# Counting edges by adding to cleared cells instead of writing them

## The edit

The scatter of a column of counts gets the operation add: the cell's old content is read and the count is added to it. The ones on the diagonal stay as they were written, so the five VectorE steps that found the cells on the diagonal and raised their counts by one are gone.

```diff
             nc.gpsimd.indirect_dma_start(out=t_cells, out_offset=bass.IndirectOffsetOnAxis(ap=cell[:, c:c + 1], axis=0),
-                                         in_=times_seen[:, c:c + 1], in_offset=None).then_inc(counted.sem, 16)
+                                         in_=times_seen[:, c:c + 1], in_offset=None, compute_op=ALU.add).then_inc(counted.sem, 16)
         seen[0] = min(RUN, seen[0] + many)
-    def count_loops(dve, c0):
-        number, near = stage[:, 0, 0:RUN], stage[:, 1, 0:RUN]
-        nc.vector.tensor_copy(number, cell[:]).then_inc(ch.sem, 1)
-        nc.vector.tensor_scalar(near, number, 1.0 / (CW + 1), ROUND, ALU.mult, ALU.add).then_inc(ch.sem, 1)
-        nc.vector.tensor_scalar(near, near, ROUND, float(CW + 1), ALU.subtract, ALU.mult).then_inc(ch.sem, 1)
-        nc.vector.tensor_tensor(near, near, number, ALU.is_equal).then_inc(ch.sem, 1)
-        nc.vector.tensor_tensor(times_seen[:], times_seen[:], near, ALU.add).then_inc(ch.sem, 1)
...
-                    count_loops(dve, 5 * NL + 6)
...
-        g.chain.passed(5 * NL + 6 + LOOP_STEPS), ...
+        g.chain.passed(5 * NL + 6), ...
```

More of the change, by code:

```diff
@@ L289, in count_edges @@
             nc.gpsimd.indirect_dma_start(out=t_cells, out_offset=bass.IndirectOffsetOnAxis(ap=cell[:, c:c + 1], axis=0),
-                                         in_=times_seen[:, c:c + 1], in_offset=None).then_inc(counted.sem, 16)
+                                         in_=times_seen[:, c:c + 1], in_offset=None, compute_op=ALU.add).then_inc(counted.sem, 16)
         seen[0] = min(RUN, seen[0] + many)
-    LOOP_STEPS = 5
-    ROUND = float(1 << 23)
-    def count_loops(dve, c0):
-        ch = g.chain
-        number, near = stage[:, 0, 0:RUN], stage[:, 1, 0:RUN]
-        dve.wait_ge(g.sorted.sem, g.sorted.at(sorted_by(len(merges)) + COUNT_STEPS))
-        nc.vector.tensor_copy(number, cell[:]).then_inc(ch.sem, 1)
-        dve.wait_ge(ch.sem, ch.at(c0 + 1))
-        nc.vector.tensor_scalar(near, number, 1.0 / (CW + 1), ROUND, ALU.mult, ALU.add).then_inc(ch.sem, 1)
-        dve.wait_ge(ch.sem, ch.at(c0 + 2))
-        nc.vector.tensor_scalar(near, near, ROUND, float(CW + 1), ALU.subtract, ALU.mult).then_inc(ch.sem, 1)
-        dve.wait_ge(ch.sem, ch.at(c0 + 3))
-        nc.vector.tensor_tensor(near, near, number, ALU.is_equal).then_inc(ch.sem, 1)
-        dve.wait_ge(ch.sem, ch.at(c0 + 4))
-        nc.vector.tensor_tensor(times_seen[:], times_seen[:], near, ALU.add).then_inc(ch.sem, 1)
     def write_loops(sp, first, tiles):
@@ L1096, in att_pass @@
             row_in[h].passed(16 * whole)
-        g.chain.passed(5 * NL + 6 + LOOP_STEPS), g.diagonal.passed(16 * LOOP_WRITES), g.added.passed(SETUP + NCH), g.evicted.passed(NL)
+        g.chain.passed(5 * NL + 6), g.diagonal.passed(16 * LOOP_WRITES), g.added.passed(SETUP + NCH), g.evicted.passed(NL)
         for s in (g.msg_done, g.agg_ready):
```

## The program it belongs to

```python
def _gcn_norm(edge_index, n_nodes):
    loop = jnp.arange(n_nodes, dtype=edge_index.dtype)
    row = jnp.concatenate([edge_index[0], loop])
    col = jnp.concatenate([edge_index[1], loop])
    deg = segment_sum(jnp.ones_like(col), col, num_segments=n_nodes)
    dinv = jnp.where(deg > 0, jax.lax.rsqrt(deg), 0.0)
    return row, col, dinv[row] * dinv[col]

def _gcn_conv(h, row, col, norm, W, b, n_nodes):
    h = h @ W.T
    return segment_sum(h[row] * norm[:, None], col, num_segments=n_nodes) + b

x = x + _L0_gnn_ref(...)   # attention over the edges
x = x + _L0_ffn_ref(...)   # two experts for all rows
x = x + _L1_gnn_ref(...)   # weighted sum over the edges
x = x + _L1_ffn_ref(...)   # two of six experts for each row
x = x + _L2_gnn_ref(...)   # three convolutions
...                        # experts, gated edges, experts
```

## The kernel as it stood

| what | value |
|---|---|
| median of three runs | 4401.57 us (4383.01 to 4406.06) |
| profiled execution, span of its core | 4408.98 us, 4407.3 us |
| busy: TensorE, VectorE, ScalarE, GpSimd | 74%, 48%, 35%, 53% |
| scatters of counts, first and last start | 845.7 us, 2439.9 us |
| GpSimd in the stage of two experts (999 to 1227 us) | 139.8 us in 144 scatters; idle 49.1 us for other engines, 44.2 us for issue |
| the five VectorE steps of count_loops | 840.37 to 842.81 us |
| gap in GpSimd after 42 scatters, after 17, after 54 | 27.1 us, 13.9 us, 56.9 us |
| gap after the two runs of six, after nine | 2.3 us, 3.1 us, 5.9 us |
| share of DMA engines, 2400 to 2450 us | 0.06 |

### Profiler output for the unedited kernel

How to read it: one execution, slowest core, us unless ns; L and a number is a source line. 1 busy time by engine, 2 the same in 40 slices (tenths; PEclk the granted TensorE clock), 3 DMA queues, 4 the chain that set the end, 5 groups by cost and what they waited for, 6 DMA issues and landing times. The chain is left out here.

```text
span 4407.3 us, 61732 instructions
## 1 busy us (share of the span) xinstructions
PE 3272.2 (74%) x18081; PEld 2741.2 (62%) x18081; DVE 2104.0 (48%) x5995; ACT 1558.0 (35%) x4195; POOL 2326.1 (53%) x2298
## 2 busy tenths in 40 slices
PE   3677666628757776745673699997959999998796
PEld 2566555414445555534663699996538888887696
DVE  5787566752244444424123111115337777777523
ACT  3565555312222222212111222221126666665431
POOL 3555555446646565563556443341437877874153
PEclk8666666658878888777886799998879999998698
DMA  6766555100046676631553587784559999996466
GB/s 197 231 202 170 156 153 146 44 22 8 10 136 227 222 231 223 212 113 46 168 167 121 176 248 234 242 248 120 157 164 257 266 262 259 260 264 164 148 214 205
DMA packets 491979, 781.07 MB, mean 177 GB/s; under 512 B 154329, under 2 KB 296994, under 8 KB 491394
## 3 DMA queue, kind: packets, MB, share of 16 engines
q1 hardware_dynamic: 359986, 501.76, 35.8%
q0 software_dynamic: 122608, 266.94, 24.5%
q10 hardware_dynamic: 9056, 8.43, 0.6%
HBM read 603.29 MB, written 173.59 MB: 176 GB/s over the span
## 5 line engine op out<-in xcount | busy, mean ns | idle before, releaser
L881 POOL DMA_INDIRECT featT<-t_att,src_i x416 | 402.1, 967 | 341.9 <-DVE ag_msg L1002 210.2
L1769 POOL DMA_INDIRECT eg_early<-t_edge,src_i x312 | 487.9, 1564 | 172.2 <-issue 88.3
L289 POOL DMA_INDIRECT t_cells<-times_seen,cell x416 | 407.4, 979 | 305.3 <-issue 124.7
L881 POOL DMA_INDIRECT sum_rows<-t_row,src_i x416 | 393.8, 947 | 287.1 <-PE ps L1218 127.4
L1088 PE MATMUL ps<-ag_hot,ag_msg 128*128 128x128 f32 x1664 | 403.5, 400 | 172.4 <-issue 114.9
L1088 PEld LDWEIGHTS ps<-ag_hot,ag_msg 128*128 128x128 f32 x1664 | 345.1, 287 | 209.9 <-issue 197.9
L1817 PE MATMUL ps<-eg_w,eg_rT 128*128 128x256 f32 x1664 | 435.3, 384 | 0.0
L1496 PE MATMUL ps<-cv_cells,cv_high 128*128 128x384 f32 (+2 forms) x1200 | 323.4, 350 | 92.1 <-DMA cv_cells<-t_cells 92.1
L1136 PE MATMUL ps<-sum_w1g,sum_eaT 64*128 64x256 f32 x1248 | 218.2, 477 | 212.0 <-ACT sum_kept L1180 144.1
L1199 DVE TENSOR_TENSOR featT<-featT,ps 128x256 f32 x416 | 175.3, 421 | 380.5 <-remote 171.4
L1180 ACT COPY sum_kept<-ps 128x1024 f32<-128x1024 f32 x156 | 157.9, 1012 | 513.0 <-remote 258.5
(11 more groups left out here) (454 smaller groups left out, 6744.6 us busy)
## 6 DMA issues: line engine op xcount, KB each, us to landing
cv_cells<-t_cells SPq DMA_DIRECT2D x225, 384.0 KB
t_pre<-sum_kept SPq DMA_DIRECT2D x156, 512.0 KB
eg_early<-t_pre SPq DMA_DIRECT2D x156, 512.0 KB
t_cells<-zeros SPq DMA_DIRECT2D x21, 1664.0 KB
cv_cells<-t_cells SPq DMA_DIRECT2D x75, 448.0 KB
xn<-in_L_ffn_W SPq DMA_DIRECT2D x57, 512.0 KB
xn<-in_L_ffn_expert_w SPq DMA_DIRECT2D x110, 256.0 KB
ag_trow<-t_dst SPq DMA_DIRECT2D x87, 256.0 KB
```

Source lines behind the costliest of these rows:

```text
L289: nc.gpsimd.indirect_dma_start(out=t_cells, out_offset=bass.IndirectOffsetOnAxis(ap=cell[:, c:c + 1], axis=0), in_=times_seen[:, c:c + 1], ...
L881: nc.gpsimd.indirect_dma_start(out=rows[:, j, :], out_offset=None, in_=table, in_offset=bass.IndirectOffsetOnAxis(ap=src_i[:, n:n + 1], ax ...
L1769: nc.gpsimd.indirect_dma_start(out=early[:, q % ES, n % 2, :], out_offset=None, in_=t_edge, in_offset=bass.IndirectOffsetOnAxis(ap=src_i[: ...
```

## Timing with the edit

The kernel now needs 1.4% more time.

| | before | after |
|---|---|---|
| median | 4401.45 us (4383.01 to 4412.9, 10 runs) | 4460.27 us (4450.51 to 4472.07, 10 runs) |
| ratio | 1 | 1.014, 95% interval 1.0122 to 1.0158 |
| span of the profiled execution | 4407.3 us | 4448.1 us |

The changed kernel is 58.8 us slower at the medians. The first profile fence is from the page of the changed kernel: the software queue (packets, MB, share of the 16 DMA engines), and groups with busy us, mean ns and idle time before. Behind it stands the queue's line of the kernel before.

What follows compares the result with a forecast made beforehand. GpSimd's longer scatter issue was to cost what exceeds each stage's slack: 12 + 17 + 19 + 6 - 2.4 = 52 us on 4401.6, giving 4453 us, between 4402 and 4495, with chance 0.82 of slower.

Steps and rivals of the forecast that it cites:

- The price of a scatter: GpSimd's issue of the 416 scatters of counts: operation add costs about 0.56 us each, 233 us of GpSimd time in all.
- The rival, that the surcharge belongs to long rows: Extra 0.56 us belongs to 2 KB rows; a four-byte scatter stays at 0.98 us, kernel 4399 us; chance of same 0.15.
- The DMA side: DMA engines during the scatters: nearly idle in those stretches, so a longer transfer should cost little by itself.
- Two experts, predicted 12 us late: Stage's 144 scatters: 81 us more, about 49 disappear in waits for TensorE; last moves from 1226 to about 1260, past 1251.
- Dispatch 17 us and collection 19 us: Dispatch: 30 scatters, next stage's gather 3.4 us after, 17 late; last 48 before cells' load: 27 against some 8 slack, 19.
- The router's two runs and the expert tiles: Two runs of six scatters in the router and 55 scatters between expert tiles: perhaps 6 us together.
- The first 59 scatters and the 54 in the weighting: The first 59 scatters and the 54 of finish_sums: fit into gaps of 14 to 57 us.
- 2.4 us saved on VectorE: End of attention: the five VectorE steps go, 2.4 us saved against the added cost.

## Looking back

### Why the prediction was right, and where its parts were not

The main cause of the 58.8 us is the time for which GpSimd issues each scatter. With the addition the step from one scatter to the next is 1.86 us instead of 1.26, and GpSimd then ends the stages that carry the scatters. The evidence is a kernel with plain scatters and idle memsets behind each, at a step of 1.83 us: it took 4463.98 us (ratio to before 1.0144, interval 1.0079 to 1.0209) for the adding one's 4460.27, and its stages with scatters add up to 984.8 us for 992.3. Taking the addition out of the changed kernel brought it to 4408.3 us. The 58.8 us are a net figure: the longer step also lifted hold-ups of the other engines, which made one stage 19 us shorter.

- **The price of a scatter was taken from the kernel's one accumulating gather, 0.56 us over its plain sister.** Right: the scatter's mean went from 0.979 to 1.594 us, 0.61 us more, though it moves four bytes a row and the gather 2 KB. The rival, that the surcharge belongs to long rows, is ruled out. The Trainium skill, DMA: Bandwidth & Descriptors, section SWDGE vs HWDGE vs iDMA, says that for DMAs issued from GpSimd a Q7 core runs C++ to compute the descriptor bytes. The traces would fit that, as the scatter with more packets holds GpSimd longer: 144 packets and 1.55 us, for some 32 and 0.96. That the number of packets makes the time was not tested by itself. The same page, in its section Anatomy of one DMA, calls descriptor generation "small, variable". Whether that is what fills GpSimd's time at an issue no run here shows; the time itself, 0.98 or 1.59 us a scatter, is not small here, and it decides.
- **The DMA side was called nearly free.** Right, as the kernel with plain scatters at a step of 1.83 us shows, although the software queue's share in a stretch of the stage of two experts rose from 1.5% to 21.6%. The reason given, engines nearly idle, held only in part: it was read from 50 us of the collection (share 0.06), and between the expert tiles the share was 0.51 before the change.
- **Two experts, predicted 12 us late.** The direction and the mechanism were right, the size was half: 24.5 us in the profiles, and 24.1 us at the medians with the addition in this stage alone (4423.09 for 4398.95). The step that failed is the sum. The 144 scatters needed 86 us more and not 81 (139.8 to 226.2 us), and the waits took up 39 us and not 49. So the run from first to last scatter grew by 47.3 us, from 227.3 to 274.6, and not by some 32 to 34. Of the gap of 26.6 us behind it 3.7 us remain, so 22.9 us were slack, and some 24.5 us are left over.
- **Dispatch 17 us and collection 19 us.** Measured 18.5 and 21.5. In both the scatters ran up to the end of the stage already.
- **The router's two runs and the expert tiles, 6 us together.** The two runs of six cost 6.7 us; the tiles cost nothing (266.1 us for 274.3), GpSimd's waits there held the 36 us that the 55 scatters took more.
- **The first 59 scatters and the 54 in the weighting were to fit into gaps of GpSimd; the router's nine had no term.** This step failed. The nine cost 5.6 us. The 42 at attention's end cost 7.6: their run grew by 28.2 us, and of the gap of 27.1 us behind it 6.5 us remain, so only 20.6 were slack. The weighting became 19.1 us shorter; with the addition in its 54 scatters alone the whole kernel took 4381.63 us for 4398.95, ratio 0.9963 (0.9937 to 0.9988). The gap of 57 us behind those scatters was read as slack given by other engines' work. Most of it was made by the scatters: beside plain ones at a step of 1.26 us VectorE lost 54.4 us in seven waits in that stage, and none of these waits is there at 1.86 us.
- **2.4 us saved on VectorE.** Not to be seen: plain scatters without those steps took 4408.32 us, ratio 1.0023.

That the total came within about 7 us of the 4453 forecast is in part luck, as errors offset each other: two experts, attention's end and the nine were 26 us too cheap, and the weighting was 19 us too dear.

### What to carry to other kernels

Price an option of an instruction by the kernel's own instruction that already has it: the accumulating gather's 1.56 us foretold the scatter's 1.59. Filler on an idle engine is free only until it ends the stage, so compare its run, with its new step, to each stage separately. And before a gap behind filler is booked as slack, look whether the other engines show waits without a cause beside it: such a gap can be the filler's own doing, and then a slower pace makes it smaller. Such waits alone prove nothing, as they also stand in a stage that no version changed: compare the stage at two paces.

### What the runs showed that was not expected

Back-to-back plain scatters of 128 four-byte cells hold the other engines up. At a step of 1.26 us, VectorE, ScalarE and TensorE have gaps that the profile puts down to "remote" or "issue". In the short normalization stage VectorE's three are 3.1 to 3.3 us and go from about the twelfth scatter (first gap at 941 us, scatters from 927.5) to a few us after the last one; in the weighting the longest is 12.8 us and in the stage of two experts 31.0. At a step of 1.53 us, reached with two useless memsets after each scatter, VectorE has no "remote" wait in these three stages, and the kernel took 4337.84 us for 4398.95, ratio 0.9854 (0.9827 to 0.9881): 61 us faster than before and 122 us faster than the changed kernel. Attention's end, two experts and the weighting took 72.0, 228.7 and 88.6 us for 81.8, 253.8 and 124.9. The time over the step is thus not monotonic: 4401 us at 1.26, 4338 at 1.53, 4464 at 1.83. Below lie the hold-ups, above the stages that GpSimd ends. What is held up (the passing of semaphores, the instruction stream, or the recording of events) was not tried and stays open; that a slower pace ends it is shown by the two kernels with plain scatters and memsets, and the changed kernel, with a step of 1.86 us and no memsets, has none in these stages either. Where between 1.26 and 1.53 us it ends was not measured.

The sum over the edges has such waits too, beside the plain gathers that no version changed: VectorE waits 171 us there as "remote" in the kernel before, 198 in the changed one and 179 at the step of 1.53. Whether those are hold-ups by the gathers, which a slower pace would lift, was not tried.
